# Two graph-attention layers: later turns of the first tiles' rows, and adjacency loads issued by ScalarE

**Profiler page.** How to read it: one execution, slowest core, us unless ns; L and a number is a source line. 1 busy time by engine, 2 the same in 40 slices (tenths; PEclk the granted TensorE clock), 3 DMA queues, 4 the chain that set the end, 5 groups by cost and what they waited for, 6 DMA issues and landing times.

```text
span 1481.3 us, 36591 instructions
## 1 busy us (share of the span) xinstructions
PE 1441.9 (97%) x12888; PEld 1268.5 (86%) x12888; DVE 1221.6 (82%) x2794; ACT 903.5 (61%) x772; POOL 363.5 (25%) x517
## 2 busy tenths in 40 slices
PE   8689899999999999999999999999999999999998
PEld 7668688888888888888888888888888888888887
DVE  5999888888888888988888888877777777777775
ACT  6998888888888888988888888863000000000000
POOL 0003232433333242433324233332111111111111
PEclk9899899999999999999999999999999999999999
DMA  9379999999999999999999999951111111111110
GB/s 326 131 246 364 350 343 341 338 349 331 338 351 325 352 330 348 341 342 344 333 350 327 354 341 336 344 159 48 64 53 56 61 53 55 55 55 59 53 53 25
DMA packets 160252, 348.94 MB, mean 236 GB/s; under 512 B 78464, under 2 KB 108032, under 8 KB 127456
## 3 DMA queue, kind: packets, MB, share of 16 engines
q1 hardware_dynamic: 154592, 335.78, 69.4%
q0 software_dynamic: 5056, 12.46, 2.2%
q10 hardware_dynamic: 576, 0.33, 0.2%
HBM read 302.38 MB, written 29.36 MB: 224 GB/s over the span
## 4 chain that ended last, share of the span: by engine, by line
PE 88%; DVE 4%; ACT 2%; issue 1%; POOL 1%; DMA 1%; DVEq 0%; ACTq 0%; POOLq 0%; SPq 0%
PE psum L1263 56%; PE psum L1352 29%; PE psum L1315 1%; DVE masks L838 1%; PE psum L1278 1%; POOL veps L1162 1%; DMA words<-codes 1%; PE psum L1272 0%; DVE edges L759 0%; ACT present L478 0%; ACT edges L486 0%; DVE edges L750 0%; POOL rstd L1164 0%; DVE codes L764 0%; ACT s_row L468 0%
## 5 line engine op out<-in xcount | busy, mean ns | idle before, releaser
L1263 PE MATMUL psum<-wts_neg,masks 128*128 128x258 f16 x3968 | 883.4, 274 | 0.5 <-DVE masks L838 0.5
L1263 PE MATMUL psum<-wts_pos,masks 128*128 128x258 f16 x3968 | 883.3, 273 | 0.0
L478 ACT ACTIVATE present<-adj_in,sig_bias 128x2048 fp8e3<-128x2048 int32 x256 | 504.1, 1992 | 1.9 <-DMA adj_in<-in_adj 1.9
L1263 PEld LDWEIGHTS psum<-wts_neg,masks 128*128 128x128 fp8e4 x3968 | 386.3, 97 | 51.9 <-issue 0.6
L1263 PEld LDWEIGHTS psum<-wts_pos,masks 128*128 128x128 fp8e4 x3968 | 387.4, 98 | 50.2
L1352 PE MATMUL psum<-s_row,masks 128*128 128x258 f16 x3584 | 411.1, 273 | 0.3 <-DVE masks L838 0.3
L1162 POOL TENSOR_TENSOR veps<-mv,eps 128x1 f32<-128x1 f32 x128 | 152.2, 1189 | 997.9 <-DVE mv L899 997.9
L1352 PEld LDWEIGHTS psum<-s_row,masks 128*128 128x128 fp8e4 x3584 | 349.0, 97 | 51.9 <-issue 0.5
L838 DVE TENSOR_SCALAR masks<-words 128x1024 uint16<-128x1024 uint16 x768 | 276.9, 429 | 73.0 <-DMA words<-codes 51.3
L486 ACT ACTIVATE edges<-s_row,neg_thr 128x2048 int8<-128x2048 f32 x128 | 255.2, 1995 | 66.8 <-DVE codes L764 66.5
L676 ACT ACTIVATE acc<-psum,scale_first 128x258 f32<-128x258 f32 x64 | 30.4, 477 | 414.6 <-PE psum L1352 353.3
(11 more groups left out here) (150 smaller groups left out, 953.9 us busy)
## 6 DMA issues: line engine op xcount, KB each, us to landing
adj_in<-in_adj SPq DMA_DIRECT2D x256, 1024.0 KB, 7.1
words_dram<-words SPq DMA_DIRECT2D x64, 256.0 KB, 6.3
present<-words_dram SPq DMA_DIRECT2D x64, 256.0 KB, 2.4
xh_dram<-scratch POOLq DMA_DIRECT2D x64, 128.0 KB, 5.2
wts_pos<-in_x SPq DMA_DIRECT2D x16, 256.0 KB, 8.9
x_res<-xh_dram SPq DMA_DIRECT2D x64, 64.0 KB, 1.7
out<-scratch SPq DMA_DIRECT2D x64, 64.0 KB, 1.6
x_res<-in_x POOLq DMA_DIRECT2D x62, 64.0 KB, 5.5
```

The costliest lines, as they stand in the source:

```text
L478: nc.scalar.activation(present[:, q, :].bitcast(FLAG), adj_in[:, q, :], ACT.Sigmoid, bias=sig_bias[:, 0:1], scale=64.0, saturate=False).th ...
L1263: last = nc.tensor.matmul(acc_ps[b][kind][:, 0:COLS], stationary(masks[:, b, kind], j), wts[:, j, :], start=(n == 0), stop=(n == TILES - 1))
```

**Starting point.**

- time, median of 3 runs: 1482.62 us (1481.04 to 1482.7)
- profiled execution: time / span: 1482.83 us / 1481.3 us
- TensorE matmul busy: 1441.9 us (97%)
- TensorE weight load busy: 1268.5 us (86%)
- VectorE / ScalarE / GpSimd busy: 1221.6 (82%) / 903.5 (61%) / 363.5 us (25%)
- chain that ended last, by engine: PE 88%, DVE 4%, ACT 2%
- mean granted TensorE clock: 0.99
- adjacency loads: issues, time to landing: 256 of 1 MB, 7.1 us

**Reference program.**

```python
def _L0_gnn_ref(node_features, adjacency_matrix, W, b_W, a_vec, b_a):
    h = node_features @ W.T + b_W
    a1, a2 = (a_vec[:D_OUT], a_vec[D_OUT:])
    e = (h @ a1)[:, None] + (h @ a2)[None, :] + b_a[0]
    e = jnp.where(e > 0, e, 0.2 * e)
    scores = jnp.where(adjacency_matrix > 0, e, jnp.float32(NEG_INF))
    return jax.nn.softmax(scores, axis=1) @ h
...
def _L1_gnn_ref(X, A, W_fc, b_fc, w_att, b_att):
    H = X @ W_fc + b_fc
    scores = (H @ w_att[:d])[:, None] + (H @ w_att[d:])[None, :] + b_att
    scores = jnp.where(A > 0, scores, jnp.float32(NEG_INF))
    return jax.nn.softmax(scores, axis=1) @ H
x = _layernorm(x + _L0_gnn_ref(x, adj, ...), axis=-1)
x = _layernorm(x + _L1_gnn_ref(x, adj, ...), axis=-1)
```

**Patch.** TensorE's two small jobs, at positions 6 and 24 of every tile from 5 on before, now stand at 50 and 63 in tiles 5 to 12, 36 and 58 in 13 to 20, 20 and 42 in 21 to 28, 12 and 32 in 29 to 36, and 6 and 24 from 37 on; two jobs of tile 3 move by 8 and 2 positions. The adjacency loads from tile 5 on (`feed`) move from SyncE's list to ScalarE's, between its activations; SyncE keeps the transposing DMA and the store of the words.

```diff
@@ SyncE
-            def iteration(n, u=0, fed=True, turned=True, stored=True):
+            def iteration(n, u=0, turned=True, stored=True):
                 if stored:
                     store_words(n + 1, u)
-                if n <= 2:
+                if turned:
                     turn_words(n + 2, u)
-                if fed:
-                    feed(0, n + 4, u)
-                    feed(1, n + 4, u)
-                if turned and n > 2:
-                    turn_words(n + 2, u)
-                if fed:
-                    feed(2, n + 4, u)
-                    feed(3, n + 4, u)
...
@@ ScalarE
+            def feed(q, n, u=0):
+                t = 2 * u + n
+                act.wait_ge(present_made, 4 * (t - 1) + q + 1)
+                act.sem_inc(act_passed, 1)
+                act.dma_start(adj_in[:, q, :], adj_v[n % 2, ds(u + n // 2, 1), :, q, :].rearrange(
+                    "o p c -> p (o c)")).then_inc(adj_landed[q], 16)
+
-            def iteration(n, u=0, last=False):
+            def iteration(n, u=0, last=False, fed=True):
                 copy_acc(n - 1, u)
+                if not last and n >= 2:
+                    feed(3, n + 3, u)
                 if n >= 3:
                     copy_x1T(n - 2, u)
                 if not last:
                     make_present(0, n + 3, u)
                     make_present(1, n + 3, u)
+                    if fed:
+                        feed(0, n + 4, u)
                     if n == 2:
                         copy_x1T(0)
                     make_signs(2, n + 3, u)
+                    if fed:
+                        feed(1, n + 4, u)
                     make_present(2, n + 3, u)
                     make_signs(3, n + 3, u)
+                    if fed:
+                        feed(2, n + 4, u)
                     make_present(3, n + 3, u)
...
@@ TensorE
+            STAGES = ((5, 13, (50, 63)), (13, 21, (36, 58)), (21, 29, (20, 42)), (29, 37, (12, 32)),
+                      (37, TILES - 3, (6, 24)))
+
-            def iteration(n, u=0):
+            def iteration(n, u=0, at=(6, 24)):
...
                 if n == 3:
-                    jobs += [(8, lambda: make_h1(0, older=False)), (36, lambda: transpose_x1(1, 1)),
-                             (56, lambda: make_h1(1))]
+                    jobs += [(16, lambda: make_h1(0, older=False)), (36, lambda: transpose_x1(1, 1)),
+                             (58, lambda: make_h1(1))]
                 if n >= 4:
-                    at = (44, 62) if n == 4 else (6, 24)
                     jobs += [(at[0], lambda: transpose_x1(t - 2, b)), (at[1], lambda: make_h1(t - 2))]
...
-            for t in range(2, 5):
+            for t in range(2, 4):
                 iteration(t)
-            with pe.Fori(0, (TILES - 8) // 2) as u:
-                for k in range(2):
-                    iteration(k + 5, u)
+            iteration(4, at=(44, 62))
+            for begin, end, at in STAGES:
+                with pe.Fori((begin - 5) // 2, (end - 5) // 2) as u:
+                    for k in range(2):
+                        iteration(k + 5, u, at)
```

More of the change, by code:

```diff
@@ L358, in _ @@
                 feed(q, 4)
-            def iteration(n, u=0, fed=True, turned=True, stored=True):
+            def iteration(n, u=0, turned=True, stored=True):
                 if stored:
                     store_words(n + 1, u)
-                if n <= 2:
+                if turned:
                     turn_words(n + 2, u)
-                if fed:
-                    feed(0, n + 4, u)
-                    feed(1, n + 4, u)
-                if turned and n > 2:
-                    turn_words(n + 2, u)
-                if fed:
-                    feed(2, n + 4, u)
-                    feed(3, n + 4, u)
             for t in range(1, 5):
                 iteration(t)
-            with sp.Fori(0, (TILES - 10) // 2) as u:
+            with sp.Fori(0, (TILES - 8) // 2) as u:
                 for k in range(2):
                     iteration(k + 5, u)
-            iteration(TILES - 5)
-            for t in range(TILES - 4, TILES - 2):
-                iteration(t, fed=False)
+            iteration(TILES - 3)
             sp.wait_ge(present_made, 4 * TILES)
@@ L410, in _ @@
                 load_h1(g)
-            iteration(TILES - 2, fed=False, turned=False)
+            iteration(TILES - 2, turned=False)
             sp.wait_ge(edges_high, TILES)
@@ L415, in _ @@
                 load_words(t, t, first=True)
-            iteration(TILES - 1, fed=False, turned=False, stored=False)
+            iteration(TILES - 1, turned=False, stored=False)
             for b in range(2):
@@ L623, in _ @@
                 iteration(t)
-            with act.Fori(0, (TILES - 8) // 2) as u:
+            with act.Fori(0, (TILES - 10) // 2) as u:
                 for k in range(2):
                     iteration(k + 5, u)
+            iteration(TILES - 5)
+            iteration(TILES - 4, fed=False)
             def high_first(g):
```

**Estimate beforehand.** The prediction took TensorE to bound the kernel where the change acts: 1482.6 us less 9 us of wait and slow clock gave 1473.6 us, with the moved loads adding nothing. It predicted 1474.0 us, 8 times in 10 between 1469 and 1482 us.

**After the run.** Run time went up by 9.8%.

The changed kernel takes 1642.68 us (median of 4 runs, 1622.96 to 1675.37), before 1482.57 us: ratio 1.0978, interval 1.095 to 1.1007, so 9.8% slower. (The ratio leaves out the two longest executions, in which the granted clock was 0.95, against 0.96 in the others.

A forecast was written before the change was run, and what follows sets the result against it.

The forecast's parts named there:

- TensorE bounds the kernel and only its lost time counts: Where the change acts, TensorE is always busy once running, 14.05 us per tile of 128 matmuls; only its lost time moves the end.
- Its longest wait by far is the turn of x1, 6.5 us: In tile 5, the first with its turn at position 6, TensorE waits 6.5 us in one piece for VectorE's normalised rows.
- The wait of 6.5 us and the slow clock behind it, 9.5 us, go: From 150 to 200 us, 6.5 us of wait and about 3 us of slow clock vanish with the turn at position 50.
- its milder other side: VectorE does not catch up and the wait returns in small pieces at each stage, about 1480 us; no separate chance given.
- ScalarE has room for four issues of 0.34 us a tile: ScalarE waits 1.6 us a tile, so four load issues, 1.3 us a tile, would just fit even unhidden.
- Words leave the loads' queue and may arrive sooner; that lies off the path: With the adjacency loads issued by ScalarE, words may arrive sooner, without bearing on the end time; no size given.
- VectorE's 45.9 us of waits for words in 50 tiles, read as room: VectorE's waits for words were taken as room to catch up 9.7 us over 32 tiles, 0.3 us each.
- two queues slowing each other: Issues hold ScalarE up, making ScalarE or VectorE 0.4 us a tile slower than TensorE, near 1494 us; slower overall: chance 0.10.

**Why the prediction was wrong.**

The forecast was 1474.0 us, 1469 to 1482, by moving two of TensorE's small jobs later in the early tiles and by letting ScalarE issue the adjacency loads. The kernel took 1642.68 us; the profiled execution took 1630.68 us, 148 us more than before.

**The main cause.** Moved to ScalarE, the loads sit in another queue than the DMA that transposes the codes. In one queue the loads issued behind a transpose did not hold it up (no landing over 9.7 us, and over 10.7 us with the later positions alone); in two they did. The median transpose went from 8.0 to 10.1 us between 200 and 880 us, and the longest from 9.7 to 24.6 us, with four 1 MB loads issued behind it. The transpose lies in a ring with VectorE: VectorE makes a tile's codes, the DMA transposes them, VectorE unpacks the masks and only then makes the next codes. From tile 4 on this ring took 16.64 us a tile in the mean, against TensorE's 14.43 us, which makes 130 us over 59 tiles; 19 us more were lost in one piece at tile 3. So the ring sets the pace, and TensorE, which had been busy without a gap between 200 and 900 us, waits for rows and masks. Its waits grew by 110 us in the whole span, and its busy time by 39 us for the same matmuls, as the granted clock falls in and after the longer waits (0.963 in the mean, 0.99 before).

The Trainium skill, page "DMA: Bandwidth & Descriptors", section "Queues, rings and completion order", says that each DMA engine takes turns between the queues that have work for it, packet by packet. The traces agree as far as they go: both kinds of DMA landed later once in two queues (the loads 8.6 instead of 7.1 us). Turns by packet would hurt the transpose most, if the page's packets are those that the profile counts. The transpose is some 1,100 packets under 512 B, about 69 for each of the 16 DMA engines, and a 1 MB load is 9 packets of 7.2 KB for each. So every packet of four such loads would find its turn before the transpose is through. At the 341 GB/s of before, 4 MB take 12 us, and with 8.0 us for the transpose itself that is an estimate of 20 us, beside the 24.6 us measured. No run changed the packets, so this part is argued. The same page, section "Issuing engines are not separate DMA queues", says that starting DMAs from several engines saves only the issuing time. That time is 0.34 us a load here, and hidden, so there was nothing to gain; the measurement adds that the split can cost, here 148 us.

**How it was shown.** With the loads alone moved to ScalarE the kernel took 1639.5 us, and with the later positions alone 1478.5 us, so the move of the loads is all of the loss. Moving the transposes of tiles 7 to 62 to ScalarE's queue too gave 1521.2 us, and moving only the transposes, loads left with SyncE, gave 1534.91 us, 56 us more than the later positions alone. So what hurts is two queues, not who issues. Holding two loads a tile back until the transpose had landed, in two queues, gave 1529.91 us, and no landing over 11.9 us. These undo 109 and 101 of the 148 us. What remains is the same ring by the times at which the transposes were issued. With both in ScalarE's queue, 20 us went at tile 3, whose transpose was still in SyncE's queue, and 20 us by a pace of 14.78 us a tile, as the transpose left 1.1 us after its codes. With two loads held back, 4 us went early and 44 us by a pace of 15.18 us, as the median transpose took 8.9 us. There the second load still went out beside the transpose, within 0.1 us of it; that this is why it took 8.9 and not 8.0 us is not shown. Each variant but the later positions alone was run once.

**Step by step.**

- "TensorE bounds the kernel and only its lost time counts", at 14.05 us a tile. TensorE was the bound before, but its tile took 14.43 us: the 911 matmuls of 100 us include the small jobs. After the change it was not the bound, when 32% of the chain was the transpose.
- "Its longest wait by far is the turn of x1, 6.5 us." It is the longest from tile 2 on. The whole kernel's longest is 9.6 us, for the masks of the first tiles before 100 us, which the change does not touch.
- "The wait of 6.5 us and the slow clock behind it, 9.5 us, go." Right in that place: 457 matmuls from 150 to 200 us in the changed kernel, 369 before. As a sum it was mis-sized: with the later positions alone the kernel won 0.26%, 3.9 us by the ratio, of 9. VectorE had not caught up where the stages step back by 14 and 16 positions at once, and waits came back there (8.0 us lost in three stretches of 50 us, 6.7 us of it in the two near these steps). The forecast had named this as its milder other side, at 1480 us.
- "ScalarE has room for four issues of 0.34 us a tile." Right: they run in its queue under the activations.
- "Words leave the loads' queue and may arrive sooner; that lies off the path." This is the step that failed, in both halves. They arrived 2 us later, and they were not off the path: VectorE's 45.9 us of waits for words in 50 tiles, read as room, were the sign that the ring of codes and words already took nearly a tile's time. The 8.0 us of the transpose and about 6.3 us from landing to the next issue (362.6 to 368.96 us in the trace after) make an estimated 14.3 us, just under TensorE's 14.43 us. So there was room for 0.1 us, and the transpose took 2.1 us more at the median.
- The other side named, "two queues slowing each other", named two queues in contention, but with ScalarE's issues beside them and not with the transpose as the DMA that suffers. It priced this at 0.4 us a tile, 1494 us. The ring ran 2.2 us a tile over TensorE's in the mean, and single transposes landed 10 us late and more.

**What to carry to other kernels.**

In this kernel the latency-critical DMA (the transpose) was protected by standing ahead of the bulk loads in the same queue. That protection fell away when one of the two moved to another engine's queue, whichever it was, and came back in good part when the loads waited for the transpose. Before moving DMAs to another engine, close every ring in the trace that has a DMA in it and compare its length with the bottleneck's tile time; the waits of an engine off the bottleneck for a DMA are no spare room if that engine feeds the DMA. Take the bottleneck's tile time from one tile start to the next, with its small jobs in it. Moving a wait later only pays if the engine waited for can catch up.

**What the runs showed of the hardware.**

- With the DMA engines busy all the time (share 1.00 to 1.05), a transposing DMA of 256 KB landed in 8.0 us at the median with the loads in its own queue and in 10.1 us beside loads in another queue (200 to 880 us). The worst took 24.6 us, with four 1 MB loads issued behind it in the other queue.
- The DMA engines' busy share stayed near 1.00 while the rate between 200 and 880 us fell from 341 to 289 GB/s: the share is no measure of the bytes moved.
- A 1 MB load went out in packets of 7.2 KB in the mean; around one 256 KB transpose some 1,100 packets were under 512 B.
- A load's issue takes 0.33 us on SyncE and 0.34 us on ScalarE at the median. A transpose's takes 1.2 us at the least; on ScalarE it showed as idle time before the next activation (27.0 us between 200 and 900 us), which the loads' issues did not.
